# A graph-transformer layer on one core: in-degrees from one-hot products, scattered rows of 512 floats instead of 520

### What does this kernel compute?

```python
xn = _batchnorm(x, norm1_g, norm1_b)          # x: (10000, 512), already layer-normalised
msg = xn[edge_index[0]]
agg = jax.ops.segment_sum(msg, edge_index[1], num_segments=N)
deg = jax.ops.segment_sum(jnp.ones((E,), x.dtype), edge_index[1], num_segments=N)
agg = agg / jnp.maximum(deg, 1.0)[:, None]
conv_out = jax.nn.relu(agg @ W_conv + b_conv)
...
return _batchnorm(conv_out + h_attn + h, norm2_g, norm2_b)
```

### What does the change do?

In-degrees are no longer carried as a 513th column of the scattered rows. The first block splits each destination into tile and row number, builds two 0/1 arrays from them (125 x 80 x 80 and 125 x 80 x 125, bf16), and multiplies them tile by tile into one 80 x 125 table of counts, which is turned; its reciprocal and its "has edges" flag stay in SBUF. `sums` and `agg` become 512 wide. SyncE no longer waits for the zero fill at the end of the first block: the first scatter does. The waits for `dst_rows` and the weights move to their users.

```diff
-    agg = nc.dram_tensor("agg", [AGG_ROWS, AGG_W], F32, kind="Internal").ap()
+    agg = nc.dram_tensor("agg", [AGG_ROWS, D], F32, kind="Internal").ap()
...
-                    for k in range(AGG_ROWS // (P * 5)):
-                        sp.dma_start(agg_z[k], zeros[:, :, :].broadcast_to([P, 5, AGG_W])).then_inc(s_zeroed, 16)
-                    sp.wait_ge(s_zeroed, 16 * (AGG_ROWS // (P * 5)))
-                    sp.wait_ge(s_dst, 16)
-                    sp.wait_ge(s_wv, 48)
+                    for k in range(ZERO_DMAS):
+                        sp.dma_start(agg_z[k], zeros[:, :, :].broadcast_to([P, 5, D])).then_inc(s_zeroed, 16)
...
+                    pe.wait_ge(s_hot, 1)
+                    for n in range(NT):
+                        m = pe.matmul(bank[0][0:NT, 0:R], in_tile[0:R, n, :], in_row[0:R, n, :],
+                                      start=(n == 0), stop=(n == NT - 1))
+                    m.then_inc(s_deg, 1)
+                    pe.wait_ge(s_deg_in, 1)
+                    pe.transpose(bank[1][0:R, 0:NT], deg_in[:, :], ident[0:NT, 0:NT]).then_inc(s_deg_t, 1)
...
                     ch.link(dve.tensor_scalar(spare[0:R, :], dst_f[0:R, :], -1.0, node_no[0:R, 0:1], ALU.mult, ALU.add))
 
+                    ch.link(dve.tensor_scalar(dst_tile[0:R, :], dst_f[0:R, :], 1.0 / R, -0.496, ALU.mult, ALU.add))
+                    ch.link(dve.tensor_scalar(dst_tile[0:R, :], dst_tile[0:R, :], ROUND, None, ALU.add))
+                    ch.link(dve.tensor_scalar(dst_tile[0:R, :], dst_tile[0:R, :], -ROUND, None, ALU.add))
+                    ch.link(dve.scalar_tensor_tensor(dst_row[0:R, :], dst_tile[0:R, :], -float(R), dst_f[0:R, :], ALU.mult, ALU.add))
+                    dve.tensor_tensor(in_tile[0:R, :, :], tile_no[0:R, None, :].broadcast_to([R, NT, NT]),
+                                      dst_tile[0:R, :, None].broadcast_to([R, NT, NT]), ALU.is_equal)
+                    dve.tensor_tensor(in_row[0:R, :, :], row_no[0:R, None, :].broadcast_to([R, NT, R]),
+                                      dst_row[0:R, :, None].broadcast_to([R, NT, R]), ALU.is_equal).then_inc(s_hot, 1)
+                    dve.wait_ge(s_deg, 1)
+                    dve.tensor_copy(deg_in[:, :], bank[0][0:NT, 0:R]).then_inc(s_deg_in, 1)
+                    dve.wait_ge(s_deg_t, 1)
+                    dve.tensor_scalar(deg_has[0:R, :], bank[1][0:R, 0:NT], 1.0, None, ALU.min)
+                    ch.link(dve.tensor_scalar(deg_rec[0:R, :], bank[1][0:R, 0:NT], 1.0, None, ALU.max))
+                    ch.link(dve.reciprocal(deg_rec[0:R, :], deg_rec[0:R, :]))
...
-            sums = sb(st, "sums", [P, C, AGG_W])
+            sums = sb(st, "sums", [P, C, D])
...
                         pool.wait_ge(s_ec, s * C + c + 1)
+                        if isinstance(s, int) and s == 0 and c == 0:
+                            pool.wait_ge(s_zeroed, 16 * ZERO_DMAS)
                         wait(pool, s_scat, (s * C + c) * 16)
...
-                        act.activation(sums[0:R, j, D:D + 1], count[par][0:R, j:j + 1], ACT.Copy)
-                        act.activation(sums[0:R, j, 0:D], bank[5][0:R, :], ACT.Copy).then_inc(s_ec, 1)
+                        act.activation(sums[0:R, j, :], bank[5][0:R, :], ACT.Copy).then_inc(s_ec, 1)
...
                         ch.link(dve.tensor_scalar(same[par][0:R, c, :], dst_rows[0:R, bass.ds(s * G + c * R, R)], dst_c, None,
-                                                  ALU.is_equal, ALU.add, accum_out=count[par][0:R, c:c + 1]))
+                                                  ALU.is_equal))
...
-                        dma_rows(sp, mean[par][0:R], agg_g[s], s_agg[par])
+                        dma_rows(sp, mean[par][0:R, :, 0:D], agg_g[s], s_agg[par])
...
-                        ch.link(dve.tensor_scalar(deg[0:R, 0, :], mean[par][0:R, :, D], 1.0, None, ALU.max))
-                        ch.link(dve.reciprocal(deg[0:R, 1, :], deg[0:R, 0, :]))
...
-                        dve.tensor_scalar(mean[par][0:R, :, D:D + 1], mean[par][0:R, :, D:D + 1], 1.0, None, ALU.min)
+                        dve.tensor_copy(mean[par][0:R, :, D], deg_has[0:R, bass.ds(s * C, C)])
...
```

More of the change, by code:

```diff
@@ L24 @@
 AGG_ROWS = 10240
+ZERO_DMAS = AGG_ROWS // (P * 5)
+ROUND = 12582912.0
 LN_EPS = 1e-5
@@ L138, in gps_layer_kernel @@
         block_mask = sb(mid, "block_mask", [P, P])
+        deg_rec = sb(mid, "deg_rec", [P, NT])
+        deg_has = sb(mid, "deg_has", [P, NT])
         first = ExitStack()
@@ L147, in gps_layer_kernel @@
         before = sb(first, "before", [P, R])
+        zeros = sb(first, "zeros", [P, 1, D])
         s_dst = sem("s_dst")
@@ L156, in gps_layer_kernel @@
             idx_f = sb(st, "idx_f", [NT, 2, R])
-            zeros = sb(st, "zeros", [P, 1, AGG_W])
+            tile_no = sb(st, "tile_no", [P, NT])
+            row_no = sb(st, "row_no", [P, R])
+            dst_tile = sb(st, "dst_tile", [P, NT])
+            dst_row = sb(st, "dst_row", [P, NT])
+            deg_in = idx_f[:, 0, :]
             node_no = sb(st, "node_no", [P, 1])
-            g_w = [sb(st, f"g_w{n}", [P, KC, D]) for n in "qkvo"]
+            g_all4 = sb(st, "g_w", [P, 4, KC, D])
+            g_w = [g_all4[:, k, :, :] for k in range(4)]
             proj2 = sb(st, "proj2", [P, 2, P])
@@ L179, in gps_layer_kernel @@
             kv_aug = flat[1][:, 0:2 * ATT_HEADS * (ATT_DH + 1)].rearrange("p (a n) -> p a n", n=ATT_DH + 1)
+            in_tile = w_qk[:, :, :].rearrange("p c n -> p (c n)").bitcast(BF16)[:, 0:NT * NT].rearrange("p (t a) -> p t a", a=NT)
+            in_row = g_all4[:, :, :, :].rearrange("p k c n -> p (k c n)").bitcast(BF16)[:, 0:NT * R].rearrange("p (t a) -> p t a", a=R)
             z_att = sb(st, "z_att", [ATT_ROWS, ATT_HEADS])
@@ L192, in gps_layer_kernel @@
             s_zeroed = sem("s_zeroed")
+            s_hot = sem("s_hot")
+            s_deg = sem("s_deg")
+            s_deg_in = sem("s_deg_in")
+            s_deg_t = sem("s_deg_t")
             s_turn = sem("s_turn")
@@ L251, in _ @@
                     ch.link(pool.iota(node_no[:, :], pattern=[[0, 1]], base=N, channel_multiplier=1,
+                                      allow_small_or_imprecise_dtypes=True))
+                    ch.link(pool.iota(tile_no[:, :], pattern=[[1, NT]], base=0, channel_multiplier=0,
+                                      allow_small_or_imprecise_dtypes=True))
+                    ch.link(pool.iota(row_no[:, :], pattern=[[1, R]], base=0, channel_multiplier=0,
                                       allow_small_or_imprecise_dtypes=True))
@@ L461, in gps_layer_kernel @@
             same = [sb(st, f"same{i}", [P, C, R]) for i in range(2)]
-            count = [sb(st, f"count{i}", [P, C]) for i in range(2)]
             repeat = sb(st, "repeat", [P, C])
             scratch = sb(st, "scratch", [P, R])
-            sums = sb(st, "sums", [P, C, AGG_W])
+            sums = sb(st, "sums", [P, C, D])
             ph = sb(st, "ph", [P, 2, D])
@@ L516, in _ @@
                 def _(pool):
-                    pool.memset(sums[:, :, D + 1:AGG_W], 0.0).then_inc(s_ch, 1)
                     def gather(s, par):
@@ L681, in turned_high @@
                             act.activation(xt_hi[:, c, :], bank[b][:, 0:G], ACT.Copy).then_inc(s_th, 1)
-                    act.wait_ge(s_ch, 1)
                     root_x(-1)
@@ L781, in repeats @@
                         dst_c = dst_f[0:R, bass.ds(s * C + c, 1)]
+                        if isinstance(s, int) and s == 0 and c == 0:
+                            dve.wait_ge(s_dst, 16)
                         ch.link(dve.tensor_scalar(same[par][0:R, c, :], dst_rows[0:R, bass.ds(s * G + c * R, R)], dst_c, None,
-                                                  ALU.is_equal, ALU.add, accum_out=count[par][0:R, c:c + 1]))
+                                                  ALU.is_equal))
                         ch.link(dve.tensor_tensor_reduce(scratch[0:R, :], same[par][0:R, c, :], before[0:R, :], 1.0, 0.0,
@@ L802, in step @@
                         first = isinstance(s, int) and s == 0
-                        ch = Chain(dve, s_ch, 1 + FIRST + (0 if first else s * CHAIN - 5))
+                        ch = Chain(dve, s_ch, FIRST + (0 if first else s * CHAIN - 5))
                         more = not isinstance(s, int) or s < NG - 1
@@ L827, in _ @@
                     FIRST = 9
-                    ch = Chain(dve, s_ch, 1)
-                    dve.wait_ge(s_ch, 1)
+                    ch = Chain(dve, s_ch)
                     sources(0, 0, 0)
@@ L937, in _ @@
                     pe.wait_ge(s_kv, now["gt"])
+                    pe.wait_ge(s_wv, 48)
                     for h in range(KC):
@@ L976, in _ @@
                         dve.tensor_scalar(ks_bd[:, f, :], block_mask[:, :], bank[4][:, f:f + 1], None, ALU.mult)
+                        if f == 0:
+                            dve.wait_ge(s_wv, 48)
                         i = dve.tensor_scalar(conv_hi[:, f, :], w_conv[:, f, :], scale1[:, f:f + 1], None, ALU.mult)
```

(15 more changed lines are left out.)

### What does the profiler show before the change?

The page is one execution under the profiler, slowest core; times in us unless marked ns, Lnnn a source line. Parts: engine busy times, 40 slices in busy tenths (PEclk is TensorE's granted clock), DMA queues, the critical chain, the costliest instruction groups (busy, mean ns, idle before and its releaser), DMA issues.

```text
span 3535.8 us, 36714 instructions
## 1 busy us (share of the span) xinstructions
PE 2858.3 (81%) x11661; PEld 2003.1 (57%) x11661; DVE 1880.7 (53%) x3646; ACT 1071.5 (30%) x1703; POOL 1233.3 (35%) x945
## 2 busy tenths in 40 slices
PE   4666665666662899949999999999999999999998
PEld 2445444454441566626666666666666666666666
DVE  2664444554631667765555555555555555555552
ACT  1343344443431222222222222222222222222222
POOL 0355655556651232261222222232222222222321
PEclk7888888887886999979999999999999999999999
DMA  9333333323323666620111101001111111010000
GB/s 375 95 59 67 68 67 67 58 57 67 68 47 63 162 175 176 180 73 12 36 35 36 35 24 35 24 23 35 35 35 35 35 35 31 28 35 21 26 24 24
DMA packets 155019, 227.90 MB, mean 64 GB/s; under 512 B 53582, under 2 KB 53710, under 8 KB 154800
## 3 DMA queue, kind: packets, MB, share of 16 engines
q1 hardware_dynamic: 103472, 185.22, 18.4%
q0 software_dynamic: 51456, 41.69, 6.5%
HBM read 143.55 MB, written 83.06 MB: 64 GB/s over the span
## 4 chain that ended last, share of the span: by engine, by line
PE 46%; DVE 7%; issue 2%; ACT 0%; DVEq 0%
PE bank L80 11%; PE bank L82 10%; PE bank L81 10%; PE bank L1506 8%; PE bank L1498 2%; PE bank L1490 1%; PE bank L1429 1%; DVE w_v L1753 1%; DVE gates L1713 1%; DVE z L1765 1%; PE bank L1480 0%; DVE rest L1718 0%; DVE zn_lo L1668 0%; DVE place L1709 0%; DVE parts L1717 0%
## 5 line engine op out<-in xcount | busy, mean ns | idle before, releaser
L1398 POOL TENSOR_TENSOR halves<-hid,halves 128x500 fp32r<-128x500 f32 x160 | 200.3, 1252 | 930.8 <-ACT halves L1616 930.8
L80 PE MATMUL bank<-xn_lo,ph_hi 125*128 125x512 f32 x320 | 147.6, 461 | 303.3 <-POOL ph_lo L545 303.3
L80 PE MATMUL bank<-w_lo,halves 128*125 128x512 f32 (+1 forms) x720 | 344.7, 479 | 0.0
L1760 DVE TENSOR_TENSOR hid<-hid,bank 128x500 f32<-128x500 f32 x160 | 107.9, 674 | 424.5 <-PE bank L1490 424.5
L1616 ACT ACTIVATE halves<-hid 128x500 fp32r<-128x500 f32 x160 | 99.3, 621 | 702.5 <-DVE hid L1760 702.5
L1506 PE MATMUL bank<-kvp,qz 128*125 128x512 f32 x640 | 298.4, 609 | 6.7 <-DVE qz L1730 4.4
L533 POOL DMA_INDIRECT agg<-sums,dst_now x80 | 160.8, 2010 | 384.8 <-DMA agg<-sums,dst_now 254.7
L80 PE MATMUL bank<-x_lo,w_hi 128*128 128x500 f32 (+1 forms) x720 | 293.2, 407 | 1.9 <-DVE x_lo L1675 1.9
L81 PE MATMUL bank<-x_hi,w_lo 128*128 128x500 f32 (+1 forms) x720 | 289.5, 402 | 0.0
L82 PE MATMUL bank<-x_hi,w_hi 128*128 128x500 f32 (+1 forms) x720 | 288.7, 401 | 0.0
L82 PE MATMUL bank<-w_hi,halves 128*125 128x512 f32 (+1 forms) x720 | 283.5, 394 | 0.0
(11 more groups left out here) (327 smaller groups left out, 6758.9 us busy)
## 6 DMA issues: line engine op xcount, KB each, us to landing
agg<-zeros SPq DMA_DIRECT2D x16, 1300.0 KB, 16.4
mean<-agg SPq DMA_DIRECT2D x20, 910.0 KB
xn<-in_x SPq DMA_DIRECT2D x20, 896.0 KB
u<-in_x SPq DMA_DIRECT2D x20, 896.0 KB
u_dram<-u SPq DMA_DIRECT2D x20, 896.0 KB
w_proj<-in_x SPq DMA_DIRECT2D x20, 896.0 KB
z<-u_dram SPq DMA_DIRECT2D x20, 896.0 KB
out<-z SPq DMA_DIRECT2D x20, 896.0 KB
```

Of the source, the lines that this page charges most:

```text
L80: pe.matmul(out, weights[0], moving[1], start=first, stop=False)
L1398: pool.tensor_tensor(gated_lo[0:rows, n % 2, :], whole, gated_hi[0:rows, n % 2, :].bitcast(F32), ALU.subtract).then_inc(s_gl, 1)
L1760: dve.tensor_tensor(hid[:, n % 2, :], hid[:, n % 2, :], bank[6][:, 0:G], ALU.mult).then_inc(s_hm, 1)
```

### How fast was the old version?

| | |
|---|---|
| time, median of 3 | 3540.66 us (3538.65 to 3542.51) |
| profiled execution, span | 3535.8 us |
| TensorE busy in the span | 2858.3 us (81%) |
| GpSimd busy, span | 1233.3 us (35%) |
| 182 to 1120 us: GpSimd, TensorE, VectorE, ScalarE busy of 938 us | 527.1, 568.0, 445.8, 371.6 us |
| the same stretch: granted TensorE clock, DMA share | 0.81, 0.30 |
| 40 to 86.3, 86.3 to 102, 102 to 112.6 us: DMA share | 1.06, 0.71, 0.00 |

### Faster or slower?

The edit cost 1.4% of the run time.

The changed kernel took 3590.0 us (median of 4, 3586.11 to 3593.61) against 3540.5 us before: 1.0143 times as long, 95% interval 1.0128 to 1.0157. It is slower by 49.5 us, 1.4%. The profiled executions span 3591.7 and 3535.8 us, a difference of 55.9 us: executions of one kernel differ by several us, and the one profiled of the changed kernel (3593.5 us) was among the slower of its four.

A forecast was written before the change was run, and what follows sets the result against it. The prediction took GpSimd's scatters, each held by the previous landing, to set the second block's pace, with the first block's end also on the path. 3540 + 29 - 100 gave about 3470 us; predicted 3472, 8 in 10 between 3415 and 3566.

The forecast's parts named there:

- The cost of the counts: End of first block, in series: comparisons 18 us, small products 8 us, small steps 3 us; about +29 us, all on the path.
- Releasing SyncE early buys nothing: End of first block: VectorE's list ends it, after the zero fill has landed, so SyncE's earlier release gains nothing.
- What the 8 dropped floats are worth: Second block: narrower scattered rows lose a 32-byte piece; issue falls 0.7 us, landing 8.5 to 6.3 us; -100 us.
- That landings set the pace of the second block: Second block: each scatter waits for the previous landing, three of four gaps per group; such waits total 254.7 us.
- The strongest way to the other side: Second block: rows one piece before and after, accumulating write itself costs 8.5 us, landings stay; only first block's 29 us remain, 3568 us.
- few us at most: Third block: the change gains a few us at most there.

### Why was the prediction wrong?

The main cause: the change puts 27.4 us of new work at the end of the first block, where nothing runs beside it, and what should have paid for it, the narrower scattered rows, brought no gain but a loss of some 15 to 17 us. The two parts run apart show it: the counts with rows left at 520 floats took 1.0108 times the time of the kernel before, the narrow rows without the counts 1.0066 times, and the whole change 1.0143; within the intervals of the two the parts add up to the whole. The profiled execution got 55.9 us longer, 6 us more than the medians: 30.8 us in the first block, 18.7 us in the second, 8.7 us in the last, and 2.3 us less in between. The forecast had been a gain of about 70 us, from +29 us for the counts and -100 us for the rows, with a range that ended at 3566 us (its additions are 1 to 3 us off, which changes nothing). It gave "slower" 0.26 and "same", within 2%, 0.06; a loss of 1.4%, clear of the noise, is the latter.

**The cost of the counts: right.** The forecast said +29 us, all on the path, from two broadcast comparisons (18 us), 80 small products (8 us) and small steps (3 us). The trace has 6.82 and 10.57 us for the comparisons, 7.2 us for the products, and 27.4 us from the end of the old chain to the end of the new one. The first block is 30.8 us longer; the other 3.4 us lie before the added instructions, and that stretch varies from run to run: in the six kernels whose first block is unchanged, or differs only in the width of the zero fill, the whole block took 113.2 to 116.3 us. With the counts and 520-float rows it took 139.2 us. The time per element could be read off a comparison of 2,048 elements that took 2.25 us in the trace before. The Trainium skill, page "VectorE: DVE Perf Modes", section "The TRN2 errata", gives (N + 151) / 0.96 ns for an fp32 add of two tensors; as an estimate that is 10,574 ns for 10,000 elements, and this comparison took 10,568.

**Releasing SyncE early buys nothing: right.** The change lets SyncE leave the first block without waiting for the zero fill of the sum table. But the fill had landed before the block ended (DMA share 0.00 from 102 to 112.6 us in the kernel before), and the block ends with VectorE's list in either kernel.

**What the 8 dropped floats are worth: the step that failed.** The prediction saw that GpSimd needs 1,257 ns to issue a gather of 2,048-byte rows and 2,002 ns for a scatter of 2,080-byte rows, took the difference for a second, 32-byte piece of each row, and from that shortened the issue by 0.7 us and the landing from 8.5 to 6.3 us. But the two instructions differ in more than width: one reads the table and one writes it, and the scatter adds to what is there. With the add taken out and the rows left at 2,080 bytes, the issue fell to 1,201 ns and the landing to 5.5 us; with the add kept and the rows halved, the issue stayed at 2,002 ns. So the extra 0.8 us of issue belongs to the add, and so do 3.0 us of the landing. In the changed kernel the issue takes 2,002 ns and the landing 8.7 us. What width alone could have given can be estimated from the half-wide rows: 2.5 us of landing for 256 floats, hence 0.08 us for 8, and at 60 landings that hold the next scatter some 5 us in all, not 100. Measured, not even these came.

**That landings set the pace of the second block: right, and that is why the error was costly.** The forecast took three of four scatters to be held by the landing before; in the trace of the kernel before, 61 of 79 start 0.9 to 1.2 us after it. With the add taken out, landings were 3.0 us shorter and the kernel took 3397.6 us, 140 us less than before; from the first scatter to the last it was 800.3 us instead of 937.3. The path was the right one, the change just does not shorten it. Not all of the shorter wait comes back as time, 6.9 of 9 us per group of four (the forecast counted on 5 of 6.6): with plain writes GpSimd's subtractions wait instead for the rounded values that ScalarE makes for them (`ph_hi`), 149.8 us in all against 19.6 before, as its timeline there shows.

```profile
475.45 1.29 POOL L545 TENSOR_TENSOR ph_lo<-ph,ph_hi 125x512 fp32r<-125x512 f32 x1 [3.69 <-ACT ph_hi L662]
...
483.95 1.27 POOL L545 TENSOR_TENSOR ph_lo<-ph,ph_hi 125x512 fp32r<-125x512 f32 x1 [4.55 <-ACT ph_hi L662]
```

**The strongest way to the other side was named, with too low a time.** It said that landings might stay and only the 29 us remain, 3568 us. That the add is what makes the scatter slow was right; but landings did not stay, they got longer: where the scatter adds, their minimum is 8.5 us in both kernels with rows of 512 floats and 8.2 us in all four with 520, and from the first scatter to the last it is 953.0 and 954.4 us against 937.3 to 939.7. That is the second part of the loss, shown by the narrow rows without the counts (1.0066 times the time, 1.0040 to 1.0091) and by 520-float rows put back into the changed kernel (3580.7 us, scatter span 939.7). Nothing in the trace before told of it. Why 512 floats land later than 520 stays open: the step between rows of the table in HBM and the one between tiles in SBUF changed together with the width, and rows of 512 floats in a table of 520 were not tried. The Trainium skill, page "DMA: Bandwidth & Descriptors", section "How a descriptor splits into AXI transactions", says that a piece which does not start on a multiple of 256 bytes costs extra, for bytes that are fetched but not used. By that rule alone the rows of 2,048 bytes should not have landed later than those of 2,080, and the measurement, a minimum of 8.5 against 8.2 us, says the opposite.

**The last 8.7 us are located, not explained.** They lie in the last block, whose instructions the change leaves alone. Each number comes from one execution, and executions of one kernel differed by 4 to 16 us, so part of the 8.7 us may be that scatter. Still, both kernels with one-hot counts, the product of 0/1 arrays that the change adds, show an excess (2020.4 and 2026.3 us against 2011.4 to 2015.9 in the six others). There VectorE's small routing steps are longer, here two of them in the kernel before and then in the changed one (groups by line; busy us, mean ns of one, idle before):

```profile
L1693 DVE SCALAR_TENSOR_TENSOR pick<-shifted,descend 125x64 f32<-125x64 f32 x20 | 11.7, 585 | 0.7
L1709 DVE SCALAR_TENSOR_TENSOR place<-place,one_hot 125x64 f32<-125x64 f32 x20 | 14.7, 736 | 0.7
```

```profile
L1733 DVE SCALAR_TENSOR_TENSOR pick<-shifted,descend 125x64 f32<-125x64 f32 x20 | 15.1, 756 | 0.7
L1749 DVE SCALAR_TENSOR_TENSOR place<-place,one_hot 125x64 f32<-125x64 f32 x20 | 17.4, 869 | 0.7
```

In the kernel with one-hot counts and 520-float rows the two take 760 and 882 ns, in the six others 501 to 678 and 716 to 785. TensorE's wait for the end of that chain grew from 79.3 to 90.3 us over the block. The change also keeps two small bf16 tables of this block in another tile and shifts the addresses behind them. Moving the tables alone changed the time of the kernel before by a factor of 1.0004 (0.9994 to 1.0014), and moving them with the later addresses shifted by 1.0001 (0.9991 to 1.0011), so it is neither. How the engines fall in step is a guess that no run tested; the cause stays open.

The third and fourth blocks gained 2.3 us together, near the "few us at most" that the forecast allowed for.

### What carries over to other kernels?

Before a difference between two instructions is put down to one property, count how many properties differ: a gather and an accumulating scatter differ in direction and in the add as well as in the width, and one run with only the add removed (issue 2,002 to 1,201 ns, landing 8.5 to 5.5 us) settles it. A cut of 1.5% of a transfer's bytes should be priced first as 1.5% of the part that goes by bytes, and a larger gain believed only with a row that shows the step. Where, as here, a block begins only when every engine has ended the one before, work put behind the last instruction of a block is paid in full, however idle the other engines are: the 27.4 us of counting came back whole in a first block 30.8 us longer, and would have to run beside something to be cheap.

### What did the runs show of the hardware that was not expected?

The accumulating indirect write of 125 rows costs GpSimd 2.0 us per issue at 256, 512 and 520 floats alike, and 1.2 us without the add. Its landing is 6.2 us at 256 floats, 8.7 at 512 and 8.5 to 8.6 at 520: of the last two, the wider row is the quicker one, for a reason that stays open. Without the add it is 5.5 us at 520. The Trainium skill, page "DMA: Bandwidth & Descriptors", section "Anatomy of one DMA", gives about 2.0 us plus the bytes at 436 GB/s for one transfer issued by GpSimd; as an estimate that is 2.6 us for 125 rows of 2,048 bytes, and no indirect transfer in these runs, with or without the add, has a median under 4.4 us.
